# Convolution stage: four buffers for q and for k and v, paired transposes, stores of q on SyncE

### What does this kernel compute?

```python
qkv = jnp.einsum('bchw,oc->bohw', x, w_qkv)
dw = jax.lax.conv_general_dilated(qkv, w_dw, window_strides=(1, 1), padding=[(2, 2), (2, 2)], ..., feature_group_count=3 * TD)
agg = jnp.einsum('bgihw,goi->bgohw', dw.reshape(B, G, DIM, H, W), w_pw.reshape(G, DIM, DIM)).reshape(B, 3 * TD, H, W)
t = jnp.concatenate([qkv, agg], axis=1).reshape(B, h2, 3 * DIM, H * W)
q, k, v = relu(t[:, :, :DIM]), relu(t[:, :, DIM:2 * DIM]), t[:, :, 2 * DIM:]
vk = jnp.einsum('bhen,bhdn->bhed', concat([v, ones]), k)
out = jnp.einsum('bhed,bhdn->bhen', vk, q)      # then divided by its last row, projected, normalized, added to x
```

### Which lines change?

The q buffers go from two to four and the k/v buffers from three to four. The transposes of two units are put together behind every second slot (3, 5, ..., 17), and ScalarE's reading of the even unit moves by one slot. The stores of q are issued by SyncE instead of ScalarE: those of one head amid the first five loads of the next head, those of the last head at the end.

```diff
--- before.py
+++ after.py
@@ -704,6 +704,8 @@
     G32 = 4 * DIM
     G64 = 2 * G32
     VRING = 4
+    QRING = 4
+    KVRING = 4
     JOINT = NPAIR // 2
     SLOTS = PARTS * NPAIR
     UNITS = 2 * NPAIR
@@ -723,8 +725,8 @@
         grid = [m.sb(f"grid{i}", [P, 2, CH, GRID1]) for i in range(DEEP)]
         win = [m.sb(f"window{jj}", [P, KROW]) for jj in range(PARTS)]
         band = [m.sb(f"band{jj}", [P, 2, STRIPS, G64]) for jj in range(PARTS)]
-        kvf = [m.sb(f"kv_agg{i}", [P, BANK]) for i in range(3)]
-        qf = [m.sb(f"q_agg{i}", [P, 2, PLANE]) for i in range(2)]
+        kvf = [m.sb(f"kv_agg{i}", [P, BANK]) for i in range(KVRING)]
+        qf = [m.sb(f"q_agg{i}", [P, 2, PLANE]) for i in range(QRING)]
         kT = m.sb("kt_agg", [P, NPAIR, 4, P])
         vT = m.sb("vt_agg", [P, VRING, 4, 4, G32 + 1])
         vk_m = m.sb("vkb_m", [P, 2, 4, DIM, 4])
@@ -744,7 +746,7 @@
         s_tr = [m.sem("even_unit_read"), m.sem("odd_unit_read")]
         s_vk = m.sem("vkb_made")
         s_g = m.sem("vkb_read")
-        s_qst = [m.sem(f"q_agg{i}_stored") for i in range(2)]
+        s_qst = [m.sem(f"q_agg{i}_stored") for i in range(QRING)]
 
         def load_window(eng, h, jj):
 
@@ -799,18 +801,32 @@
                         sem = (s_left, s_right)[half][c % DEEP]
                         sp.dma_start(to, src.rearrange("b i (k n) -> (i k) b n", n=n)).then_inc(sem, 16)
 
-                def body(h, last):
+                def store_q(h, pair):
+                    sp.wait_ge(s_ev, h * SLOTS + 2 * NPAIR + pair + 4)
+                    dst = q_agg_d[2 * pair:2 * pair + 2, bass.ds(h, 1)]
+                    sp.dma_start(dst.rearrange("b h p n -> (h p) b n"),
+                                 qf[pair % QRING][:]).then_inc(s_qst[pair % QRING], 16)
+
+                def body(h, first, last):
                     for c in range(CHUNKS):
                         load_grid(h, c)
+                        if not first and c <= NPAIR // 2:
+                            for pair in range(max(2 * c - 1, 0), min(2 * c + 1, NPAIR)):
+                                store_q(h - 1, pair)
                         for jj in range(PARTS):
                             if c == min((jj + 1) * CHUNKS // PARTS, CHUNKS - 1) and not last:
 
                                 sp.wait_ge(s_band, h * PARTS + jj + 1)
                                 load_window(sp, h + 1, jj)
 
-                with sp.Fori(0, n_heads - 1) as h:
-                    body(h, False)
-                body(n_heads - 1, True)
+                body(0, True, False)
+                with sp.Fori(1, n_heads - 1) as h:
+                    body(h, False, False)
+                body(n_heads - 1, False, True)
+                for pair in range(NPAIR):
+                    store_q(n_heads - 1, pair)
+                for i in range(QRING):
+                    sp.wait_ge(s_qst[i], 16 * (n_heads * NPAIR // QRING + 1))
 
             @block.gpsimd
             def _(pool):
@@ -904,19 +920,14 @@
                     act.wait_ge(s_conv, h * SLOTS + s + 1 + PAST)
                     if jj < 2:
 
-                        act.wait_ge(s_tp, h * UNITS + max(s, 2))
-                        nc.scalar.activation(kvf[s % 3][:], ps_c[s % RING][:],
+                        act.wait_ge(s_tp, h * UNITS + max(s - KVRING + 3, 2))
+                        nc.scalar.activation(kvf[s % KVRING][:], ps_c[s % RING][:],
                                              ACT.Relu if jj == 0 else ACT.Copy).then_inc(s_ev, 1)
                     else:
 
-                        act.wait_ge(s_qst[pair % 2], h * (16 * NPAIR // 2) + 16 * (pair // 2 + 1))
-                        nc.scalar.activation(qf[pair % 2][:].rearrange("p b n -> p (b n)"), ps_c[s % RING][:],
+                        act.wait_ge(s_qst[pair % QRING], h * (16 * NPAIR // QRING) + 16 * (pair // QRING + 1))
+                        nc.scalar.activation(qf[pair % QRING][:].rearrange("p b n -> p (b n)"), ps_c[s % RING][:],
                                              ACT.Relu).then_inc(s_ev, 1)
-
-                def store_q(h, pair):
-                    act.wait_ge(s_ev, h * SLOTS + 2 * NPAIR + pair + 4)
-                    dst = q_agg_d[2 * pair:2 * pair + 2, bass.ds(h, 1)]
-                    act.dma_start(dst.rearrange("b h p n -> (h p) b n"), qf[pair % 2][:]).then_inc(s_qst[pair % 2], 16)
 
                 def even_unit(h, u):
                     pair = u % NPAIR
@@ -936,14 +947,11 @@
                         if s + 2 < SLOTS or not last:
                             left_copy(h, s + 2)
                         read_conv(h, s)
-                        if 2 <= s < UNITS + 2 and s % 2 == 0:
-                            even_unit(h, s - 2)
-                        if s > 2 * NPAIR:
-                            store_q(h, s - 2 * NPAIR - 1)
-                    store_q(h, NPAIR - 1)
+                        if 3 <= s < UNITS + 3 and s % 2 == 1:
+                            even_unit(h, s - 3)
 
                 act.sem_inc(s_ev, RING)
-                for i in range(2):
+                for i in range(QRING):
                     act.sem_inc(s_qst[i], 16)
 
                 for jj in range(PARTS):
@@ -953,8 +961,6 @@
                 with act.Fori(0, n_heads - 1) as h:
                     body(h, False)
                 body(n_heads - 1, True)
-                for i in range(2):
-                    act.wait_ge(s_qst[i], 16 * (n_heads * NPAIR // 2 + 1))
 
             @block.tensor
             def _(pe):
@@ -980,7 +986,7 @@
                     pe.wait_ge(s_tr[u % 2], h * NPAIR + u // 2 + 1)
                     for t in range(4):
                         last = nc.tensor.transpose(ps_t[u % 2][:, t * P:(t + 1) * P],
-                                                   kvf[u % 3][:, t * P:(t + 1) * P], keep["ident"][:])
+                                                   kvf[u % KVRING][:, t * P:(t + 1) * P], keep["ident"][:])
                     last.then_inc(s_tp, 1)
 
                 def vk(h, j):
@@ -1007,7 +1013,8 @@
                 with pe.Fori(0, n_heads) as h:
                     for s in range(SLOTS):
                         conv(h, s)
-                        if 2 <= s < UNITS + 2:
+                        if 3 <= s < UNITS + 3 and s % 2 == 1:
+                            transposes(h, s - 3)
                             transposes(h, s - 2)
                         if s in PRODUCT:
                             vk(h, PRODUCT.index(s))
```

### Where does the old version spend its time?

One profiled execution on the slowest core, in us unless ns is written; L12 is line 12 of the kernel. 1 busy time (PEld: TensorE's weight loads), 2 busy tenths in 40 slices (PEclk: granted clock), 3 DMA queues, 4 the chain that ended last, 5 costly groups with the idle time before them and its releaser, 6 DMA issues. The chain is left out here.

```text
span 5344.4 us, 113880 instructions
## 1 busy us (share of the span) xinstructions
PE 5036.1 (94%) x41044; PEld 2830.0 (53%) x41044; DVE 2674.7 (50%) x6362; ACT 2132.1 (40%) x4422; POOL 1039.5 (19%) x847
## 2 busy tenths in 40 slices
PE   7999999999979999999999999999999989999998
PEld 6787778878753333333333333333333356666666
DVE  5444444444434343343434334343343388888887
ACT  3333343433423334333333433334333345445554
POOL 3223131221300000000000000000000046666666
PEclk9999999999989999999999999999999989999999
DMA  6656566665544555555555554555555487877775
GB/s 245 286 237 265 235 259 270 249 274 240 238 158 121 130 128 126 130 123 128 123 126 125 126 129 120 133 126 128 131 124 130 110 245 264 269 264 263 258 255 194
DMA packets 418036, 999.75 MB, mean 187 GB/s; under 512 B 29696, under 2 KB 292704, under 8 KB 376928
## 3 DMA queue, kind: packets, MB, share of 16 engines
q1 hardware_dynamic: 346650, 930.39, 55.1%
q10 hardware_dynamic: 71334, 68.69, 4.1%
HBM read 567.39 MB, written 455.00 MB: 191 GB/s over the span
## 5 line engine op out<-in xcount | busy, mean ns | idle before, releaser
L973 PE MATMUL ps_conv<-grid,band 128*64 128x512 f32 x9216 | 2183.6, 615 | 178.2 <-ACT grid L900 145.5
L973 PEld LDWEIGHTS ps_conv<-grid,band 128*64 128x64 f32 x9216 | 627.7, 140 | 1333.3 <-issue 1043.2
L1155 POOL TENSOR_TENSOR q_norm_lo<-q_raw,q_norm_hi 128x512 fp32r<-128x512 f32 x320 | 415.1, 1331 | 2971.9 <-ACT q_norm_hi L1184 2971.9
L908 ACT ACTIVATE kv_agg<-ps_conv 128x512 f32<-128x512 f32 x512 | 304.6, 595 | 864.4 <-PE ps_conv L973 864.4
L607 PE MATMUL ps_qkv<-xh,wq_hi_of_half 128*128 128x512 f32 x1536 | 614.9, 400 | 20.8 <-DVE xl L581 11.4
L607 PE MATMUL ps_qkv<-xl,wq_hi_of_half 128*128 128x512 f32 x1536 | 605.7, 394 | 0.0
L607 PE MATMUL ps_qkv<-xh,wq_lo_of_half 128*128 128x512 f32 x1536 | 602.6, 392 | 0.0
L900 ACT ACTIVATE grid<-grid_left 64x544 f32<-64x544 f32 x768 | 497.3, 648 | 53.0 <-ACT q_agg L913 27.3
L913 ACT ACTIVATE q_agg<-ps_conv 128x512 f32<-128x512 f32 x256 | 152.9, 597 | 770.5 <-DMA relu_q_agg<-q_agg 575.1
L1417 PE MATMUL ps_y<-q_norm_hi,mt_hi 128*128 128x512 f32 x1024 | 418.5, 409 | 42.7 <-DVE x_y L1296 42.7
L851 DVE COPY kt_agg<-ps_tr 128x512 f32<-128x512 f32 x128 | 88.6, 692 | 696.9 <-PE ps_tr L982 696.9
(11 more groups left out here) (118 smaller groups left out, 5772.5 us busy)
## 6 DMA issues: line engine op xcount, KB each, us to landing
grid_left<-grid_left SPq DMA_DIRECT2D x384, 306.0 KB, 4.6
grid<-grid_right SPq DMA_DIRECT2D x384, 272.0 KB, 5.5
xraw<-in_x SPq DMA_DIRECT2D x32, 2048.0 KB, 10.7
relu_q<-qbuf SPq DMA_DIRECT2D x32, 2048.0 KB, 11.6
relu_q_agg<-q_agg ACTq DMA_DIRECT2D x256, 256.0 KB, 3.8
x_y<-in_x SPq DMA_DIRECT2D x32, 2048.0 KB, 13.4
out<-x_y SPq DMA_DIRECT2D x32, 2048.0 KB, 8.6
window<-kernels_displaced SPq DMA_DIRECT2D x93, 476.5 KB
```

The source lines that it names most:

```text
L908: nc.scalar.activation(kvf[s % 3][:], ps_c[s % RING][:], ACT.Relu if jj == 0 else ACT.Copy).then_inc(s_ev, 1)
L973: last = nc.tensor.matmul(ps_c[s % RING][side * G64:(side + 1) * G64, :], band[jj][:, side, r], x, start=(r == 0), stop=(r == STRIPS - 1))
L1155: nc.gpsimd.tensor_tensor(nl[c % 2][:, t], qraw(c)[:, t], nh[c % 2][:, t].bitcast(F32), ALU.subtract).then_inc(s_nl, 1)
```

### How long did it take before?

| | |
|---|---|
| time, median of 3 | 5339.77 us (5332.24 to 5340.15) |
| profiled execution: its own time, its span | 5346.09 us, 5344.4 us |
| TensorE busy (PE) | 5036.1 us, 94% |
| weight loads (PEld) | 2830.0 us, 53% |
| VectorE busy (DVE) | 2674.7 us, 50% |
| ScalarE busy (ACT) | 2132.1 us, 40% |
| convolution stage, 1480 to 4260 us of the span | PE busy 2596.68, DVE 1086.47, ACT 1049.69 us; granted TensorE clock 0.97; DMA busy share 0.51, 126 GB/s |
| stores of q (issued by ScalarE) | 256 of 256 KB, median 3.8 us from issue to landing |
| loads of the planes (issued by SyncE) | 384 of 306 KB, 4.6 us, and 384 of 272 KB, 5.5 us |

### Did it help?

New time over old: 0.9454, so faster.

| | before | after |
|---|---|---|
| time, median | 5339.96 us (5332.24 to 5341.87, 4 runs) | 5046.71 us (5045.88 to 5048.17, 4 runs) |
| ratio, 95% interval | 1 | 0.9454 (0.9437 to 0.9470) |
| span of the profiled execution | 5344.4 us | 5044.3 us |
| TensorE idle before the convolutions | 178.2 us | 37.5 us |
| TensorE busy in all | 5036.1 us | 4875.6 us |

The kernel is 293 us faster, and the two spans differ by 300.1 us. The gain lies in the convolution stage: from its first to its last convolution it takes 2395.8 us instead of 2697.9, 302 us less.

A forecast was written before the change was run, and what follows sets the result against it. TensorE was taken to set the convolution stage's pace, except where ScalarE holds it up. Savings of 140 + 60 + 80 = 280 us gave about 5060 us, range 4990 to 5150.

The forecast's parts named there:

- Stall, 140 us: Convolution stage: four q buffers let stores land before evictions need them, gaining 140 us of TensorE's 178 us idle before convolutions.
- Lower clock, 60 us: Convolutions after a stall: weight pairs every 0.86 us instead of 0.43 for some 4 us; 60 us saved in all.
- Switches, 80 us: TensorE between convolutions and transposes: a switch costs about 0.32 us; eight fewer per head over 32 heads give 80 us.
- Stores to SyncE: 256 q store issues of about 0.6 us move to SyncE, which was said to have room; no gain counted.
- Why four buffers suffice: A q eviction waits for a store issued about two 2.6 us slots earlier: 5 us against 3.8 us to land.
- The rival, loads landing late behind the stores: Stores share the loads' queue; ScalarE and VectorE wait over 9 us per head for late loads: 5380 us, chance 0.03 slower.
- The floor: Whole kernel's time with all idle time gone, put near 4990 us.

### Why was the prediction right?

The forecast was 5060 us (4990 to 5150), from 140 us of stall, 60 us of lower clock and 80 us of switches; measured were 5046.71 us, 293 us less than before. The main cause of the gain is the stall of q. With two added q buffers alone the kernel took 5122.47 us, 219.2 us less than before, and with the changed kernel put back to two q buffers it took 5247.92 us, 201 us slower. The rest are the switches: pairs of transposes take the kernel with four q buffers from 5122.47 to 5044.64 us with the stores on ScalarE, 78 us.

- Stall, 140 us: right. A q eviction on ScalarE waited for a store to land, the left copy behind it came late, and TensorE sat idle. Two added q buffers alone took TensorE's idle time before the convolutions from 178.2 to 33.2 us, 145 us; in the whole change it fell by 140.7.
- Lower clock, 60 us: right in kind and in size. I counted one spell of about 4 us at twice the weight-pair spacing in each head, and discounted it. In the trace's record of the granted clock, TensorE stood at the lower level (1.2 GHz) for 144.6 us of the convolution stage before and for 17.9 us after; 126.7 us less at half speed are about 63 us, an estimate from these times. In the window from 2000 to 3500 us the granted clock was 0.97 before and 1.00 after. The Trainium skill says in "TensorE: Matmul & The Clock Gate", "What's actually happening", that the clock is gated by how busy the array has been. The trace agrees in part: the spell of weight pairs at 0.86 us instead of 0.43 came behind an idle gap of 2.93 us, and with the gaps gone nearly all such spells went. But a gap of 2.74 us in the same head was followed by none.
- Switches, 80 us: right, once the stall is gone. A pair of slots with transposes takes 6.32 us instead of 6.63, 0.31 x 8 x 32 = 79 us, and 78 were measured (with the fourth k/v buffer, which no run took away). It is not right alone: with only the transposes paired the kernel gained 43.6 us, since TensorE's idle time until ScalarE's left copies grew by 30 us (145.5 to 175.5). The sum of the prediction held because all parts came together; its terms do not add when taken one by one (219.2 + 43.6 = 262.8 of 293). The Trainium skill says in "TensorEngine Tiling (Array Packing)", "Key Properties", that a change of tiling mode drains TensorE. The trace fits with that: the convolutions load 128x64 weights and the transposes 128x128, and there are 0.81 us of idle time before the first weight load of the transposes against 0.29 between weight pairs. No run told a drain from another cost of the switch.
- What the sum left out: the three terms measured 140.7, about 63 and about 79 us, 283 of the 300 us between the spans. With two added q buffers alone TensorE's busy time fell by 79.7 us with the same instructions, some 16 us more than the clock explains (18.0 us at the lower level there). The prediction has no term for these, and their cause is not shown. The forecast was 13 us high.
- Stores to SyncE: I called it a move that costs nothing (at 0.6 us an issue, where the trace shows a median of 0.39) and that was right, but it brings nothing either. With the stores put back on ScalarE the changed kernel took 5044.64 us. The Trainium skill says in "DMA: Bandwidth & Descriptors", "Issuing engines are not separate DMA queues", that transfers issued by different engines run on the same DMA engines. The two times agree with that, and no run tests it further.
- Why four buffers suffice: I set the store's median landing of 3.8 us against two slots of 2.6 us. That margin was argued too simply. Stores take up to 10.5 us after the change (2.1 at least, 4.2 median), ScalarE still waits 234.4 us for them, and it is the left copies made two slots ahead that keep this from TensorE, of whose waits before the convolutions only 2.4 us end with a left copy. These waits come with the stores' move to SyncE, which issues them later, a median of 4.4 us after the eviction instead of 2.1: with the stores put back on ScalarE no eviction of q waited for a store, though they took up to 8.9 us.
- The rival, loads landing late behind the stores: they do land later (6.1 us instead of 4.6, and 6.1 instead of 5.5), but VectorE waits for them about as long as before (177.0 and 171.4 us), and no wait of TensorE ends with a copy that VectorE makes of them.
- The floor, given as near 4990 us with all idle time gone, has no working beside it and comes out higher by the trace: TensorE sits idle 37.5 us before convolutions after the change, and taking that away as well would leave a span of about 5007 us, an estimate that leaves all else as it is.

### What carries over to other kernels?

A store that frees a buffer is on the path of everything behind the wait for it, on the same engine, whatever that feeds: follow the wait from the engine that idles (TensorE, for a copy) to the instruction ahead of that copy (an eviction) and to what that one waits for (a store), and add buffers there before moving the issue to another engine. Judge the ring by when a store is issued, by its longest landing and by how many steps of work lie ready ahead, not by the median landing. Price a saving from the stage with its stalls gone: shorter work between two stalls can be given back in the next one, and is only fully paid once the stall is removed.

### What did the runs show of the hardware that was not expected?

A stall cost more than its idle time, but not each time. In the kernel before, the stall of 2.93 us was followed by some 4 us of weight pairs at 0.86 us; the next one in the same head, nearly as long, was followed by twelve convolutions in 2.79 us, which is full speed. In the windows below, the granted clock stands behind the busy times: 0.86 over the 12 us after the first stall, which is the lower level (half) for some 3.4 us of them, and 1.00 after the second.

```profile
2518.42 2.79 PE L973 MATMUL ps_conv<-grid,band 128*64 128x512 f32 x12 [2.74 <-ACT grid L900]
```

```profile
2503.50:2515.50 12.00, 12.00 (x48) 3.65 (x48) 3.22 (x12) 3.69 (x6) 0.00 (x0) 0.86 0.59 154
2518.42:2522.00 3.58, 3.58 (x18) 1.39 (x20) 0.00 (x0) 2.68 (x6) 0.00 (x0) 1.00 0.95 302
```

So the clock's part of a stall is read from the granted clock and the spacing after it, stall by stall, and not from the busy time. With two added q buffers alone TensorE's idle time before the convolutions fell by 145 us and its busy time by 79.7 us; the time at the lower level fell from 144.6 to 18.0 us, which is about 63 us of the 79.7, an estimate.
